# Window attention: row maxima from masked copies of q and k, and stack buffers loaded by halves

## The edit

Each high part of q and k gets two masked copies on VectorE, in the partitions that it has (8 groups of 16 channels): q's copies keep even or odd groups (`sided`), k's keep one head's channels (`headed`). `score` multiplies 32 rows of them, a pair of groups at a time, in place of the 96-row stacks, with 128 queries and 128 columns in one matmul, so that a step has 8 matmuls instead of 16, of four windows and two of the four pairs; the two banks take different rows of the array. The maxima come from the high parts alone; the exponentials still use all three products. The stacks are now read by `score_t` alone: two buffers each instead of three, loaded by halves, the first in the unit's own turn and the second in the next, and the scratch has three slots instead of two. On ScalarE `qk_high_part` now comes ahead of `top_out` and `o_out` of a step, and `v_out` ahead of `o_out`.

```diff
...
-K_LOADS = Q_LOADS * HEADS
+STACK_LOADS = Q_LOADS * (1 + HEADS)
...
-        eye32, top_rows = sb("eye32", [P, P]), sb("top_rows", [P, HEADS])
+        eye32, top_rows = sb("eye32", [P, P]), sb("top_rows", [P, 3 * HEADS])
...
-        qs = [sb(f"qs{s}", [STACK, 2, HALVES, PAIRS, WPH, TOK], F16) for s in range(3)]
-        ks = [sb(f"ks{s}", [STACK, HEADS, HALVES, PAIRS, WPH, TOK], F16) for s in range(3)]
+        qs = [sb(f"qs{s}", [STACK, 2, HALVES, PAIRS, WPH, TOK], F16) for s in range(2)]
+        ks = [sb(f"ks{s}", [STACK, HEADS, HALVES, PAIRS, WPH, TOK], F16) for s in range(2)]
+        sided = [sb(f"sided{s}", [P, HALVES, WPH, 2, TOK], F16) for s in range(2)]
+        headed = [sb(f"headed{s}", [P, HALVES, WPH, HEADS, TOK], F16) for s in range(2)]
...
-        scratch = nc.dram_tensor("qk_scratch", [2, 2, 2, HALVES, P, HALF], F16, kind="Internal").ap()
+        scratch = nc.dram_tensor("qk_scratch", [3, 2, 2, HALVES, P, HALF], F16, kind="Internal").ap()
...
-        q_in, k_in = ([sem(f"{n}_in{s}") for s in range(3)] for n in "qk")
+        stack_in = [[sem(f"stack_in{half}{s}") for s in range(2)] for half in range(HALVES)]
+        masked = sem("masked")
...
-            sp.wait_ge(cleared, 8)
+            sp.wait_ge(cleared, 6)
+
+            def load_k(s, hold, half):
+                for part in range(PARTS):
+                    rows = scratch[hold, 1, int(part == 1), half].rearrange("(p r) n -> r p n", r=2 * C)
+                    for side in range(2):
+                        for h in range(HEADS):
+                            a, k0 = side * C + h * HD, part * 2 * C + side * C + h * HD
+                            sp.dma_start(ks[s][k0:k0 + HD, h, half].rearrange("k p w n -> k p (w n)"),
+                                         rows[a:a + HD]).then_inc(stack_in[half][s], 16)
+
+            def load_q(s, hold, half):
+                for part in range(PARTS):
+                    rows = scratch[hold, 0, int(part == 2), half].rearrange("(p r) n -> r p n", r=2 * C)
+                    for side in range(2):
+                        k0 = part * 2 * C + side * C
+                        sp.dma_start(qs[s][k0:k0 + C, side, half].rearrange("k p w n -> k p (w n)"),
+                                     rows[side * C:(side + 1) * C]).then_inc(stack_in[half][s], 16)
 
             def move(u, c, k):
                 if within(u, 0, UNITS - 2):
@@ -455,31 +475,24 @@
                         sp.wait_ge(z_ready, HALVES * (u - 3))
                     load_x(u + 2, (c + 2) % UN)
                 if has_c(u):
-                    place_rows(HALVES * (u - 1), (c - 2) % 3, 1)
+                    place_rows(HALVES * (u - 1), (c - 2) % 2, 1)
                 if has_x(u):
-                    s, hold = c % 3, c % 2
+                    s, hold = c % 2, c % 3
                     sp.wait_ge(qk_low, 4 * u + 2)
                     sp.dma_start(scratch[hold, 1].rearrange("a h p n -> p a h n"), qk[:, 1, :, :, :]).then_inc(k_stored, 16)
-                    sp.wait_ge(k_stored, 16 * (u + 1))
-                    for part in range(PARTS):
-                        rows = scratch[hold, 1, int(part == 1)].rearrange("h (p r) n -> r (h p) n", r=2 * C)
-                        for side in range(2):
-                            for h in range(HEADS):
-                                a, k0 = side * C + h * HD, part * 2 * C + side * C + h * HD
-                                sp.dma_start(ks[s][k0:k0 + HD, h].rearrange("k h p w n -> k (h p) (w n)"),
-                                             rows[a:a + HD]).then_inc(k_in[s], 16)
+                if has_s(u):
+                    load_k((c - 1) % 2, (c - 1) % 3, 1)
+                    load_q((c - 1) % 2, (c - 1) % 3, 1)
+                if has_x(u):
                     sp.wait_ge(qk_low, 4 * u + 4)
                     sp.dma_start(scratch[hold, 0].rearrange("a h p n -> p a h n"), qk[:, 0, :, :, :]).then_inc(q_stored, 16)
                 if has_s(u):
-                    place_rows(HALVES * (u - 1) + 1, (c - 1) % 3, 0)
+                    place_rows(HALVES * (u - 1) + 1, (c - 1) % 2, 0)
                 if has_x(u):
+                    sp.wait_ge(k_stored, 16 * (u + 1))
+                    load_k(s, hold, 0)
                     sp.wait_ge(q_stored, 16 * (u + 1))
-                    for part in range(PARTS):
-                        for side in range(2):
-                            rows = scratch[hold, 0, int(part == 2)].rearrange("h (p r) n -> r (h p) n", r=2 * C)
-                            k0 = part * 2 * C + side * C
-                            sp.dma_start(qs[s][k0:k0 + C, side].rearrange("k h p w n -> k (h p) (w n)"),
-                                         rows[side * C:(side + 1) * C]).then_inc(q_in[s], 16)
+                    load_q(s, hold, 0)
             run(sp, move)
...
-            pe.wait_ge(prepared, 1 + 3 * HEADS)
+            pe.wait_ge(prepared, 1 + 2 * HEADS)
...
-            def score(u, c, k, i):
-                s, half = (c - 1) % 3, i // 4
+            def score(u, c, i):
+                b, half = (c - 1) % 2, i // 4
                 if i == 0:
-                    pe.wait_ge(k_in[s], 16 * K_LOADS * (floor(c, k, -1, 3) + 1))
-                    pe.wait_ge(q_in[s], 16 * Q_LOADS * (floor(c, k, -1, 3) + 1))
+                    pe.wait_ge(masked, 4 * u)
                 if i > 0 or within(u, 2, UNITS + 1):
                     pe.wait_ge(max_ready, STEPS * (u - 1) + i)
-                for j in range(2):
-                    w = (2 * i + j) % WPH
-                    for p in range(PAIRS):
-                        for side in range(2):
-                            last = nc.tensor.matmul(scores[side * TOK:(side + 1) * TOK, j, :].rearrange("q (h p m) -> q h p m", h=HEADS, p=PAIRS)[:, :, p, :],
-                                                    qs[s][0:KROWS, side, half, p, w, :],
-                                                    ks[s][0:KROWS, :, half, p, w, :], start=True, stop=True)
+                for j in range(4):
+                    w = 4 * (i // 2 % 2) + j
+                    for bank in range(2):
+                        p = 2 * (i % 2) + bank
+                        rows = slice(2 * C * p, 2 * C * (p + 1))
+                        last = nc.tensor.matmul(scores[:, bank, j * P:(j + 1) * P],
+                                                sided[b][rows, half, w, :, :].rearrange("k a n -> k (a n)"),
+                                                headed[b][rows, half, w, :, :].rearrange("k h m -> k (h m)"), start=True, stop=True)
                 last.then_inc(s_done, 1)
 
-            def score_t(u, c, i):
-                s, half = (c - 2) % 3, i // 4
+            def score_t(u, c, k, i):
+                s, half = (c - 2) % 2, i // 4
                 if i % 4 == 0:
+                    pe.wait_ge(stack_in[half][s], 16 * STACK_LOADS * (floor(c, k, -2, 2) + 1))
                     pe.wait_ge(rows_in[half], 64 * (u - 1))
                 if i > 0 or within(u, 3, UNITS + 2):
                     pe.wait_ge(probs_ready, STEPS * (u - 2) + i)
...
+                    if i < 4 and has_x(u):
+                        qk_high_part(u, i)
                     if i == 0 and has_c(u):
                         top_out(u - 2, 1)
                     if i == 0 and has_rest(u):
                         o_out(HALVES * (u - 2))
-                    if i < 4 and has_x(u):
-                        qk_high_part(u, i)
                     if i == 4 and has_s(u):
                         top_out(u - 1, 0)
+                    if i in (4, 5) and has_s(u):
+                        v_out(u, c, i - 4)
                     if i == 4 and has_c(u):
                         o_out(HALVES * (u - 2) + 1)
-                    if i in (4, 5) and has_s(u):
-                        v_out(u, c, i - 4)
...
 
-            def qk_low_part(u, j):
+            def qk_low_part(u, c, j):
                 which, half = (1, 1, 0, 0)[j], j % 2
                 dve.wait_ge(qk_high, 4 * u + j + 1)
                 nc.vector.scalar_tensor_tensor(qk[:, which, 1, half, :], misc[0][:, :], bqkv[:, which:which + 1],
                                                qk[:, which, 0, half, :], ALU.add, ALU.subtract).then_inc(qk_low, 1)
+                copies = headed[c % 2] if which else sided[c % 2]
+                for i in range(2):
+                    at = HEADS * (1 + which) + i
+                    last = nc.vector.tensor_scalar(copies[:, half, :, i, :], qk[:, which, 0, half, :].rearrange("q (w n) -> q w n", n=TOK),
+                                                   top_rows[:, at:at + 1], None, ALU.mult)
+                last.then_inc(masked, 1)
 
             def maximum(u, c, i):
                 half = i // 4
                 dve.wait_ge(s_done, STEPS * (u - 1) + i + 1)
                 if i % 4 == 0 and within(u, 2, UNITS + 1):
                     dve.wait_ge(turned, HALVES * (u - 2) + half + 1)
```

(22 more changed lines are left out.)

## The program it belongs to

```python
y = _aff(xt, alpha1, beta1, color1).reshape(B, H, W, Cc)
win = y.reshape(B, nH, WS, nW, WS, Cc).transpose(0, 1, 3, 2, 4, 5).reshape(B * nH * nW, WS * WS, Cc)
qkv = (win @ qkv_w.T + qkv_b).reshape(B_, N, 3, HEADS, hd).transpose(2, 0, 3, 1, 4)
q, k, v = (qkv[0] * hd ** (-0.5), qkv[1], qkv[2])
attn = jax.nn.softmax(jnp.einsum('bhnd,bhmd->bhnm', q, k), axis=-1)
out = jnp.einsum('bhnm,bhmd->bhnd', attn, v).transpose(0, 2, 1, 3).reshape(B_, N, Cc)
out = out @ proj_w.T + proj_b
x = shortcut + out (back in image order)
```

## Baseline

| | before |
|---|---|
| time, median of 3 (lowest to highest) | 9164.3 us (9160.2 to 9167.1) |
| profiled execution: its time / span of the profile | 9141.04 us / 9139.3 us |
| TensorE matmul busy, whole span | 7775.2 us (85%) |
| VectorE / ScalarE / GpSimd busy | 4241.4 (46%) / 4433.5 (49%) / 1536.0 us (17%) |
| 2400 to 4000 us (inside the attention): TensorE / VectorE / ScalarE busy | 1300.66 / 816.18 / 766.74 us |
| granted TensorE clock in that stretch, share of full speed | 0.93 |
| DMA share and traffic in that stretch | 0.50, 114 GB/s |

### One profiled run, no edit

One profiled execution on the slowest core, in us unless ns is written; L12 is line 12 of the kernel. 1 busy time (PEld: TensorE's weight loads), 2 busy tenths in 40 slices (PEclk: granted clock), 3 DMA queues, 4 the chain that ended last, 5 costly groups with the idle time before them and its releaser, 6 DMA issues. The chain is left out here.

```text
span 9139.3 us, 325341 instructions
## 1 busy us (share of the span) xinstructions
PE 7775.2 (85%) x142834; PEld 4172.1 (46%) x142834; DVE 4241.4 (46%) x4219; ACT 4433.5 (49%) x4967; POOL 1536.0 (17%) x2469
## 2 busy tenths in 40 slices
PE   6995888887888888888888899989998999888886
PEld 2442666665666666666666422223333333323322
DVE  2444554554555554555555333335554555434433
ACT  3552444444444444444444566644443444355554
POOL 2333000000000000000000144420000000122222
PEclk9996999999999999999999999999999999999998
DMA  9994555544545544454455366654444445466665
GB/s 269 278 280 116 114 116 115 117 109 111 115 114 115 116 112 113 117 117 113 115 117 116 95 156 156 158 135 156 157 152 138 154 152 156 138 179 178 180 174 156
DMA packets 1090973, 1318.59 MB, mean 144 GB/s; under 512 B 155600, under 2 KB 890576, under 8 KB 1073520
## 3 DMA queue, kind: packets, MB, share of 16 engines
q1 hardware_dynamic: 917488, 881.88, 40.5%
q0 software_dynamic: 135552, 402.80, 13.9%
q10 hardware_dynamic: 36864, 16.79, 0.8%
HBM read 688.88 MB, written 557.06 MB: 136 GB/s over the span
## 5 line engine op out<-in xcount | busy, mean ns | idle before, releaser
L694 ACT ACTIVATE at_probs<-at_ps_t 128x1024 f32<-128x1024 f32 x1024 | 1048.3, 1024 | 1500.2 <-PE at_ps_t L590 1491.3
L756 DVE TENSOR_REDUCE at_top<-at_ps_s 128x16 bf16<-128x1024 f32 x1024 | 1258.8, 1229 | 1015.5 <-PE at_ps_s L575 964.8
L1023 PE MATMUL layer_ps<-layer_x_parts,layer_taps 128*128 128x512 f16 x4644 | 1177.2, 397 | 256.5 <-DVE layer_x_parts L1240 236.9
L1023 PE MATMUL layer_ps<-layer_h_parts,layer_taps 128*128 128x512 f16 x4644 | 1113.0, 380 | 12.9 <-DVE layer_y L1260 12.9
L1246 DVE TENSOR_TENSOR layer_h_parts<-layer_hidden,layer_h_parts 128x2048 f16<-128x2048 f32 (+1 forms) x195 | 443.8, 2276 | 951.7 <-ACT layer_h_parts L1211 951.7
L575 PE MATMUL at_ps_s<-at_ks,at_qs 96*64 96x128 f16 x16384 | 692.2, 229 | 203.6 <-DMA at_qs<-qk_scratch 114.5
L590 PE MATMUL at_ps_t<-at_qs,at_ks 98*64 98x128 f16 x16384 | 708.2, 230 | 182.7 <-issue 180.0
L1023 PEld LDWEIGHTS layer_ps<-layer_x_parts,layer_taps 128*128 128x128 f16 x4644 | 424.8, 99 | 959.6 <-issue 336.8
L1199 ACT ACTIVATE layer_hidden<-layer_ps,layer_bias 128x2048 f32<-128x2048 f32 (+1 forms) x195 | 384.0, 1969 | 967.0 <-PE layer_ps L1023 967.0
L622 PE MATMUL at_ps_sums<-at_probs,at_sum_marks 128*32 128x64 f32 x32768 | 647.7, 231 | 166.1 <-issue 164.5
L590 PEld LDWEIGHTS at_ps_t<-at_qs,at_ks 98*64 98x64 f16 x16384 | 522.3, 114 | 484.0 <-issue 416.0
(11 more groups left out here) (104 smaller groups left out, 9436.3 us busy)
## 6 DMA issues: line engine op xcount, KB each, us to landing
layer_x<-y SPq DMA_DIRECT2D x128, 1088.0 KB, 6.4
qk_scratch<-at_qk SPq DMA_DIRECT2D x256, 512.0 KB, 2.9
y<-layer_y POOLq DMA_DIRECT2D x248, 512.0 KB, 7.5
at_ks<-qk_scratch SPq DMA_DIRECT2D x1536, 64.0 KB
at_qs<-qk_scratch SPq DMA_DIRECT2D x768, 128.0 KB, 4.0
pos_x<-in_x SPq DMA_DIRECT2D x512, 128.0 KB, 7.6
y<-pos_y POOLq DMA_DIRECT2D x512, 128.0 KB, 6.8
at_x<-y SPq DMA_DIRECT2D x128, 512.0 KB, 5.5
```

Of the source, the lines that this page charges most:

```text
L694: nc.scalar.activation(probs[i % NPROBS][:, :, :], scores_t[:, :, :], ACT.Exp).then_inc(probs_ready, 1)
L756: nc.vector.tensor_reduce(top[half][:, :, 2 * (i % 4):2 * (i % 4) + 2].rearrange("q k j -> q j k"), scores[:, :, :].rearrange("q j (k m) - ...
L1023: last = nc.tensor.matmul(out[:, t, :], taps[:, wpart, t // 2, shift, :], src[:, bank_slots(t, shift), part, 2:2 + QW], start=(shift == 0 ...
```

## Expected

TensorE was taken to bound the attention, busy 1300.7 of 1600 us. Matmuls 1.7 plus waits 1.7 less VectorE 0.1 made 3.3 us x 128 = 422 us; with 19 us at the start, 8725 us, 8 in 10 between 8550 and 8930.

## On the chip

Change in run time: -7.1%.

| | before | after |
|---|---|---|
| time, median | 9162.25 us | 8506.96 us (8498.01 to 8520.9) |
| ratio of the times (95% interval) | | 0.9295 (0.9269 to 0.9322) |
| profile's span | 9139.3 us | 8496.3 us |
| granted TensorE clock over the span | 0.943 | 0.964 |
| TensorE matmuls | 142834 | 134642 |

What follows compares the result with a forecast made beforehand.

Steps and rivals of the forecast that it cites:

- The instruction stalls of TensorE stay: In the attention, TensorE's instruction stalls were to remain as before, so the sum gave them no gain.
- the more numerous loads: Strongest way to slower: with the copies they hold up maxima and stacks, about 9300 us; chance of slower 0.05.
- The halved score matmuls: Attention scores, 16 to 8 matmuls a step: 0.21 us times 8 steps, 1.7 us a unit, if row groups overlap.
- The waits: TensorE's attention waits for q's stack, low parts and v's copies: 2.4 us a unit held, 1.7 us counted as gain.
- start-up: At the kernel's start, two memsets of 6.9 us and two casts of 2.6 us go, 19 us.
- The added VectorE work: Eight added copies a unit on a half idle VectorE in the attention, giving back perhaps 0.1 us.

## Afterwards

### Why the prediction fell short

The direction was right; 8725 us were forecast and 8507 us measured. The main cause of the measured gain is one that the prediction left out: the loads of the stacks by halves. With that alone, the kernel before took 8814.6 us, 0.9662 of its time (0.9634 to 0.9690), 309 of about 650 us.

The prediction's sum was 3.3 us for each of the attention's 128 units (a unit took 33.3 us): 1.7 us of matmuls, 1.7 us of waits, less 0.1 us for VectorE. Measured were 4.63 us: 0.54 us of TensorE's work and 1.98 us of waits, and in addition 0.90 us of stops and 1.20 us of clock that the sum had at nothing. The first two alone make 323 us instead of the forecast 422 us, so the number missed by no more than 218 us partly by luck: the matmuls, priced too high, made up for half of what was left out.

- **"The instruction stalls of TensorE stay" is the step that failed.** These stops, in which TensorE stands in the middle of matmuls with no wait that the profile shows, were 3.58 us of the 33.3 us of a unit before and 2.68 of 28.7 us after. Many of the long ones fell where loads of 64 and 128 KB filled the DMA engines: around the 60 stops of over 1.2 us before, the DMA share was 0.79, against 0.50 over the stretch from 2400 to 4000 us; one of 4.25 us, with six loads of q's stack issued half a microsecond into it, had a share of up to 1.13. With the loads by halves alone the stops fell to 1.88 us a unit at the same instruction count. With whole loads put back into the changed kernel, 18 in a row where before there were 12 and 6, they rose to 7.11 us, and the time to 1.0251 of that before. The prediction saw the more numerous loads only as a risk.
- **The clock had no term.** TensorE's granted clock fell from 2.4 to 1.2 GHz behind long stops (43 of 52 falls in the stretch before) and behind the wait for q's stack (9 falls), and stayed there for several us after TensorE went on. At half clock a unit lost 2.05 us before, 0.85 us after, and 0.85 us with the loads by halves alone. With loads by halves alone, shorter stops thus paid twice: 1.70 us in stops and 1.20 us in clock.
- **The halved score matmuls were priced too high as an exchange.** The forecast was 0.21 us for each of the 8 steps of a unit, 1.7 us a unit. The run of score matmuls did shrink by 0.21 us, and issuing the new matmuls twice cost 204 us (228 us by the ratios to the kernel before), close to the 0.21 us x 1024 steps = 215 us of the sum. But the new run starts 0.10 us later behind the run ahead of it, so a step gained 0.12 us, about 1 us a unit by the timeline; from the kernel with loads by halves to the changed one, at the same loss of clock, TensorE's busy time fell by 1347.96/52 - 1413.51/55.75 = 0.57 us a unit. The Trainium skill, "TensorEngine Tiling (Array Packing)", Key Properties, says that changing the tiling mode drains TensorE; the 0.10 us agree with that in direction, and no run here isolates it.
- **The waits went, as forecast, but were worth less.** Of 2.44 us a unit in waits for q's loads, the low parts and v's copies, all went (with other, smaller waits that grew, 1.98 us). Yet putting ScalarE's old order back into the changed kernel returned 2.04 us a unit of waits for the low parts and v's copies, which is 261 us, and cost only 60 us (89 us by the ratios), since the stops fell by 1.40 us a unit. A reading that fits, and no run isolates, is that instructions catch up while TensorE waits for another engine; when it doesn't wait, it runs into the stops.
- **The masked copies together, with what hangs on them**, are worth 269 us, give or take 35 us: with loads by halves and ScalarE's new order, but no copies, the kernel took 8777.1 us, 0.9589 of the time before, and the whole change 0.9295. The parts add up to about that: 0.12 us x 1024 steps = 123 us of matmuls (73 us by the busy time), 38.8 us in 52.4 units, or 95 us in the whole, of waits for q's stack, and 14 to 18 us of start-up (19 forecast).
- **The added VectorE work cost little**, eight copies of 346 ns a unit, but more than forecast: TensorE's waits for VectorE's inverse sums rose from 7.8/48 = 0.16 to 25.4/55.75 = 0.46 us a unit, where 0.1 us had been given for all of it.

Added one after the other to the kernel before, the loads by halves gave 309 us, ScalarE's order 67 us and the masked copies 269 us, each give or take some 25 to 35 us; in another order the shares could differ, as stops and waits take each other's place.

That TensorE waits for its own instructions in these stops can be seen in the record of the DMA packets: 108 of the 110 stops before ended 1.2 to 2.3 us after an instruction packet of 16,384 bytes had landed, where 23% of all moments lie so. That bursts of loads hold these packets up is inferred: they usually follow each other at about 4.5 us, and the longest twentieth of these gaps begins at 7.0 us before, at 6.4 us with loads by halves and at 10.4 us with whole loads in one row. At what point a packet is held up stays open, and so does what delays those behind the stops that remain, around which the DMA share was no higher than elsewhere (0.39 against 0.44). A small store behind each whole load brought the stops from 7.11 to 2.20 us a unit, so the pace at which bytes enter the queue counts; how much of that fall it made isn't shown, since TensorE waited 3.66 us a unit more for other things in that run, most of it for rows of maxima issued behind the longer row of transfers, and it took 9119 us.

The Trainium skill, "Runtime: NRT & Kernel Launch", Instruction fetch mechanics, says that a sequencer fetches its instructions in 16 KiB blocks over a DMA queue of its own, and calls the cost mostly hidden. The trace agrees on the size (335 packets, 5.49 MB in the stretch before) and not on the cost, 3.58 us in 33.3 us.

### What to carry to other kernels

When TensorE stops inside a run of matmuls for no wait that the profile shows, look at when its instruction packets landed and at the DMA share of that moment: a burst of loads may be what holds it up, and splitting the loads can then be a gain even where no one waits for their data. Issuing them more slowly can help too, if nothing that is needed soon stands behind them in the queue. Price a long stop with the half clock that may follow it. And test a removed wait on the chip before counting it in full, since other idle time of the same engine may take its place.

### What the runs showed of the hardware

A stop of TensorE for which the profile shows no wait ended 1.2 to 2.3 us after an instruction packet of 16,384 bytes had landed, in 108 of 110 cases before and in 176 of 179 after; of its waits for other engines and DMAs, 28 of 139 before did. A packet of 1024 bytes on the queue of the loads took 51 to 52 ns on average with loads by halves, 73.6 ns with whole loads in rows of 12 and 6, and 96.2 ns in rows of 18; with small stores between whole loads it was 61.1 ns. Matmuls of 32 rows in two alternating row groups do overlap: 8 of them with 128 columns took 0.40 us, as long as 8 in column groups before (0.41 us).
